# Two-layer graph network on one core: 15 columns of layer 0 fetched row by row from SyncE, and a new order of the last products

### Which function is being tuned?

```python
h = jnp.maximum(_layernorm(x, axis=-1), 0.0)
# layer 0 (edge_src, edge_trg are the two rows of edge_index)
neighbors = h[edge_trg]
neighbors_repr = jax.nn.relu(neighbors @ fc_w + fc_b)
agg = jnp.maximum(jax.ops.segment_max(neighbors_repr, edge_src, num_segments=n_nodes), 0.0)
x = x + jnp.concatenate([h, agg], axis=1) @ weights_matrix
h = jnp.maximum(_layernorm(x, axis=-1), 0.0)
# layer 1
msg = jax.nn.relu(jnp.concatenate([h[src], edge_attr], axis=-1) @ W_msg + b_msg)
summed = jax.ops.segment_sum(msg, dst, num_segments=n)
...
```

### What was edited?

SyncE gets a `SideRows` object in layer 0 as well: a column's 128 node numbers are brought to one partition, and over 24 groups SyncE reads them into registers and issues one 512-byte transfer per row. Where such a column is used, GpSimd issues three gathers instead of four. Registers for the next group are loaded after this group's rows, ahead of the wait and store of this group; layer 1 takes the same order and loads 5 or 6 registers a group instead of 16 every third. The node rows for the own product have one buffer instead of two and are loaded two groups later. For the last group TensorE issues `expand(g - 1)` ahead of `turn(g)`.

```diff
@@ -878,7 +878,7 @@
         self.numbers = ctx.enter_context(nc.sbuf_tensor(f"side_{name}_numbers", [1, 2, P], I32))
         self.landed, self.numbers_landed = ([semaphore(f"side_{name}_{x}{k}") for k in range(2)]
                                             for x in ("landed", "numbers_landed"))
-        self.loaded = None
+        self.loaded = []
 
     def take_numbers(self, queue, i):
 
@@ -887,27 +887,41 @@
         queue.dma_start(self.numbers[0:1, i % 2, :], self.mem.index[n][:, c + J - 1:c + J]
                         ).then_inc(self.numbers_landed[i % 2], 16)
 
-    def fetch(self, queue, engine, g, until_used):
-
+    def portion(self, g):
+
+        if g < 0:
+            return None
         i = max(k for k, start in enumerate(self.starts) if start <= g)
         after = g - self.starts[i]
-        if i + 1 < len(self.starts) and g == self.starts[i + 1] - 1:
-            self.take_numbers(queue, i + 1)
         if after >= P // SIDE_LOAD * self.every:
-            return
-        if after == 0:
-            queue.wait_ge(self.numbers_landed[i % 2], (i // 2 + 1) * 16)
-            if i >= 2:
+            return None
+        first, part = after // self.every * SIDE_LOAD, after % self.every
+        return i, first + SIDE_LOAD * part // self.every, first + SIDE_LOAD * (part + 1) // self.every
+
+    def load(self, queue, engine, g):
+
+        mine = self.portion(g)
+        if mine:
+            i, r0, r1 = mine
+            if g == self.starts[i]:
+                queue.wait_ge(self.numbers_landed[i % 2], (i // 2 + 1) * 16)
+            _, self.loaded = self.nc.values_load_multi_w_load_instructions(
+                self.numbers[0:1, i % 2, r0:r1], engines=(engine,), min_val=0, max_val=self.s.nodes - 1,
+                skip_runtime_bounds_check_because="a node's number, which the reference itself indexes with")
+
+    def fetch(self, queue, g, until_used):
+
+
+        mine = self.portion(g)
+        if mine:
+            i, r0, r1 = mine
+            if g == self.starts[i] and i >= 2:
                 until_used(queue, next(u for u, k in self.uses.items() if k == i - 2))
-        first, part = after // self.every * SIDE_LOAD, after % self.every
-        if part == 0:
-            _, self.loaded = self.nc.values_load_multi_w_load_instructions(
-                self.numbers[0:1, i % 2, first:first + SIDE_LOAD], engines=(engine,), min_val=0,
-                max_val=self.s.nodes - 1,
-                skip_runtime_bounds_check_because="a node's number, which the reference itself indexes with")
-        for r in range(SIDE_LOAD * part // self.every, SIDE_LOAD * (part + 1) // self.every):
-            queue.dma_start(self.rows[first + r:first + r + 1, i % 2, :], self.table[bass.ds(self.loaded[r], 1), :]
-                            ).then_inc(self.landed[i % 2], 16)
+            for r, number in zip(range(r0, r1), self.loaded):
+                queue.dma_start(self.rows[r:r + 1, i % 2, :], self.table[bass.ds(number, 1), :]
+                                ).then_inc(self.landed[i % 2], 16)
+        if g + 2 in self.starts[1:]:
+            self.take_numbers(queue, self.starts.index(g + 2))
 
     def wait_landed(self, eng, g):
 
@@ -967,6 +981,10 @@
 
         def sb(name, shape, dt=F32):
             return ctx.enter_context(nc.sbuf_tensor("e0_" + name, shape, dt))
+
+        def column_of(g):
+
+            return (first, g * J) if g < first.groups else (second, (g - first.groups) * J)
 
         landed, h_turned, z_ready, stored = sems("landed"), sems("h_turned"), sems("z_ready", J), sems("stored")
         hT_ready = sems("hT_ready", 2)
@@ -975,11 +993,19 @@
             semaphore(f"second_{x}") for x in ("unpacked", "index_made", "segments_made", "mask_made", "dst_made"))
         rows = sb("rows", [P, CH, J, D])
         hT = sb("hT", [P, 2, J, P])
-        node_h, node_hT = sb("node_h", [P, 2, 4, D]), sb("node_hT", [P, 4, P])
+        node_h, node_hT = sb("node_h", [P, 4, D]), sb("node_hT", [P, 4, P])
         h_loaded = sems("h_loaded", 2)
         nodes_turned, node_hT_ready, own_ready, own_added = (
             semaphore(f"e0_{x}") for x in ("nodes_turned", "node_hT_ready", "own_ready", "own_added"))
         best = sb("best", [P, CH, J, H])
+
+        def place_of(g):
+            edges, c = column_of(g)
+            return edges.n, c
+
+        gap = (first.groups, first.groups)
+        by_sync = SideRows(nc, ctx, semaphore, s, mem, "sync0", 3, 3, mem.h_dram, place_of, s.groups, gap)
+        sides = (by_sync,)
         turned = [ctx.enter_context(nc.psum_tensor(f"e0_turned{k}", [P, J, P], F32)) for k in range(2)]
         z = [ctx.enter_context(nc.psum_tensor(f"e0_z{j}", [P, H], F32)) for j in range(J)]
         beside = ctx.enter_context(nc.psum_tensor("e0_beside", [P, 512], F32))
@@ -1009,10 +1035,6 @@
             until = min(sum(between_groups(s, n) for n in range(g + 1)), first_step + SORT_PORTIONS)
             return max(0, until - max(first_step, until - between_groups(s, g)))
 
-        def column_of(g):
-
-            return (first, g * J) if g < first.groups else (second, (g - first.groups) * J)
-
         @block.gpsimd
         def _(pool):
             for g in range(s.groups):
@@ -1020,7 +1042,7 @@
                 if g == first.groups:
                     pool.wait_ge(index_made, 1)
                 reach(pool, h_turned[ch], g // CH)
-                for j in range(J):
+                for j in range(J - any(g in side.uses for side in sides)):
                     pool.indirect_dma_start(rows[:, ch, j, :], None, mem.h_dram,
                                             bass.IndirectOffsetOnAxis(mem.index[edges.n][:, c + j:c + j + 1], 0)
                                             ).then_inc(landed[ch], 16)
@@ -1091,16 +1113,23 @@
             dve.wait_ge(scanned, s.columns)
             dve.tensor_copy(mem.final[1][:], best[:, (s.groups - 1) % CH, J - 1, :])
 
+        def until_turned(eng, g):
+            eng.wait_ge(h_turned[g % CH], g // CH + 1)
+
         @block.tensor
         def _(pe):
             work = beside_on_tensor(pe)
 
             def turn(g):
                 ch, k = g % CH, g % 2
-                pe.wait_ge(landed[ch], (g // CH + 1) * (16 * J))
+                pe.wait_ge(landed[ch], gathers_until(sides, g) * 16)
                 reach(pe, hT_ready[k], g // 2)
+                source = [rows[:, ch, j, :] for j in range(J)]
+                for side in sides:
+                    if g in side.uses:
+                        source[J - 1] = side.wait_landed(pe, g)
                 for j in range(J):
-                    t = pe.transpose(turned[k][:, j, :], rows[:, ch, j, :], mem.ident)
+                    t = pe.transpose(turned[k][:, j, :], source[j], mem.ident)
                 t.then_inc(h_turned[ch], 1)
 
             def expand(g):
@@ -1113,14 +1142,16 @@
                         next(work, None)
 
             for g in range(s.groups):
+                if g == s.groups - 1:
+                    expand(g - 1)
                 turn(g)
-                if g:
+                if 0 < g < s.groups - 1:
                     expand(g - 1)
                 for u, first_tile, tiles in unit_at(g, 1):
                     pe.wait_ge(h_loaded[u % 2], (u // 2 + 1) * 16)
                     reach(pe, own_added, u)
                     for t in range(tiles):
-                        mm = pe.transpose(search.bank[:, t * P:(t + 1) * P], node_h[:, u % 2, t, :], mem.ident)
+                        mm = pe.transpose(search.bank[:, t * P:(t + 1) * P], node_h[:, t, :], mem.ident)
                     mm.then_inc(nodes_turned, 1)
                 for u, first_tile, tiles in unit_at(g, 3):
                     pe.wait_ge(node_hT_ready, u + 1)
@@ -1164,18 +1195,24 @@
         def _(sp):
             def load_nodes(u):
                 first_tile, tiles = units[u]
-                reach(sp, nodes_turned, u - 1)
-                sp.dma_start(node_h[:, u % 2, 0:tiles],
+                reach(sp, nodes_turned, u)
+                sp.dma_start(node_h[:, 0:tiles],
                              mem.h_dram[first_tile * P:(first_tile + tiles) * P, :].rearrange("(t p) d -> p t d", p=P)
                              ).then_inc(h_loaded[u % 2], 16)
 
             load_nodes(0)
+            by_sync.take_numbers(sp, 0)
+            by_sync.load(sp, mybir.EngineType.SP, 0)
             for g in range(s.groups):
                 ch, (edges, c) = g % CH, column_of(g)
+                if g == first.groups - 2:
+                    sp.wait_ge(index_made, 1)
+                by_sync.fetch(sp, g, until_turned)
+                by_sync.load(sp, mybir.EngineType.SP, g + 1)
                 sp.wait_ge(scanned, (g + 1) * J)
                 sp.dma_start(run_rows(mem.best_dram[edges.n][0:edges.rows, :], edges.columns)[:, c * H:(c + J) * H],
                              best[:, ch].rearrange("p j h -> p (j h)")).then_inc(stored[ch], 16)
-                for u, first_tile, tiles in unit_at(g, 0):
```

(5 more changed lines are left out.)

### Where does the old version spend its time?

One profiled execution on the slowest core, in us unless ns is written; L12 is line 12 of the kernel. 1 busy time (PEld: TensorE's weight loads), 2 busy tenths in 40 slices (PEclk: granted clock), 3 DMA queues, 4 the chain that ended last, 5 costly groups with the idle time before them and its releaser, 6 DMA issues. The chain is left out here.

```text
span 4580.7 us, 56005 instructions
## 1 busy us (share of the span) xinstructions
PE 3426.8 (75%) x14280; PEld 2072.5 (45%) x14280; DVE 2565.1 (56%) x5766; ACT 1297.6 (28%) x3466; POOL 3265.1 (71%) x3435
## 2 busy tenths in 40 slices
PE   1299898888999999998676666666666666666755
PEld 0144444444444444444665444444444444444433
DVE  8799988887666666666564333333333333333337
ACT  7232222212222222222464222222222222222224
POOL 0277777777777777776775777777777777777766
PEclk9999999999999999999898888889889888888875
DMA  4177777776777777777785555555555555555544
GB/s 130 57 271 271 275 272 273 273 272 249 265 262 262 262 265 263 264 264 257 210 247 172 163 160 159 161 160 161 158 161 161 159 159 162 159 162 160 157 121 133
DMA packets 377092, 933.12 MB, mean 204 GB/s; under 512 B 87166, under 2 KB 155558, under 8 KB 326728
## 3 DMA queue, kind: packets, MB, share of 16 engines
q1 hardware_dynamic: 199192, 562.76, 34.3%
q0 software_dynamic: 118784, 263.15, 21.5%
q10 hardware_dynamic: 58800, 103.64, 6.2%
HBM read 389.92 MB, written 539.28 MB: 203 GB/s over the span
## 5 line engine op out<-in xcount | busy, mean ns | idle before, releaser
L1024 POOL DMA_INDIRECT e_rows<-h_dram,index x1564 | 1483.1, 948 | 664.0 <-issue 476.3
L1340 POOL DMA_INDIRECT e_rows<-message_dram,index x1548 | 1461.7, 944 | 500.0 <-issue 471.8
L1111 PE MATMUL e_z<-fc_w,e_hT 128*128 128x512 f32 x3128 | 1435.8, 600 | 4.4 <-ACT e_hT L1147 2.7
L1074 DVE SCALAR_TENSOR_TENSOR e_best<-e_best,mask,e_z 128x512 f32<-128x512 f32 x1564 | 1168.1, 747 | 483.6 <-PE e_z L1111 389.0
L1447 DVE SCALAR_TENSOR_TENSOR e_total<-e_total,mask,e_message 128x128 f32<-128x128 f32 x1564 | 544.0, 348 | 1317.9 <-ACT e_message L1417 1267.2
L1387 PE MATMUL e_z<-e_rows,ident_wide 128*128 128x512 f32 x750 | 517.5, 778 | 607.2 <-DMA e_rows<-message_dram,index 606.7
L1111 PEld LDWEIGHTS e_z<-fc_w,e_hT 128*128 128x128 f32 x3128 | 568.2, 193 | 571.6 <-issue 460.8
L1390 PEld LDWEIGHTS e_z<-wm_attr,e_attrT 128*128 128x128 f32 x3128 | 521.3, 237 | 241.6 <-issue 241.6
L1147 ACT COPY e_hT<-e_turned 128x512 f32<-128x512 f32 x391 | 228.7, 585 | 1311.8 <-PE e_turned L1103 1302.0
L1417 ACT ACTIVATE e_message<-e_z 128x512 f32<-128x512 f32 x391 | 227.6, 582 | 1274.3 <-PE e_z L1390 1259.5
L1390 PE MATMUL e_z<-wm_attr,e_attrT 128*128 128x128 f32 x3128 | 517.7, 321 | 0.0
(11 more groups left out here) (184 smaller groups left out, 2391.8 us busy)
## 6 DMA issues: line engine op xcount, KB each, us to landing
best_dram<-e_best SPq DMA_DIRECT2D x391, 1024.0 KB
result_dram<-e_total ACTq DMA_DIRECT2D x391, 256.0 KB
e_attr<-in_edge_attr_dram SPq DMA_DIRECT2D x391, 224.0 KB
side_sync_rows<-message_dram SPq DMA_DIRECT2D x2048, 0.5 KB
e_rows<-h_dram,index POOLq DMA_INDIRECT x1564
e_rows<-message_dram,index POOLq DMA_INDIRECT x1548
e_attr<-in_edge_attr_dram SPq DMA_DIRECT2D x391, 30.0 KB
h_dram<-h SPq DMA_DIRECT2D x14, 448.0 KB
```

What stands on the lines that cost most here:

```text
L1024: pool.indirect_dma_start(rows[:, ch, j, :], None, mem.h_dram, bass.IndirectOffsetOnAxis(mem.index[edges.n][:, c + j:c + j + 1], 0)).then_ ...
L1074: dve.scalar_tensor_tensor(best[:, ch, j, :], state, mem.mask[edges.n][:, c + j:c + j + 1], z[j][:], ALU.add, ALU.max).then_inc(scanned, 1)
L1111: pe.matmul(z[j][:], hT[:, k, j, :], mem.fc_w[:], start=True, stop=True).then_inc(z_ready[j], 1)
L1340: pool.indirect_dma_start(rows[:, ch, j, :], None, mem.message_dram, bass.IndirectOffsetOnAxis(mem.index[BY_DST][:, c:c + 1], 0)).then_inc ...
```

### How fast was the old version?

| | |
|---|---|
| median of three runs (lowest to highest) | 4580.66 us (4578.94 to 4582.88) |
| the profiled execution's own time / its span | 4582.45 us / 4580.7 us |
| busy share of the span: TensorE, VectorE, ScalarE, GpSimd | 75%, 56%, 28%, 71% |
| layer 0 gathers (line 1024): count, busy, mean | 1564, 1483.1 us, 948 ns |
| layer 1 gathers (line 1340): count, busy, mean | 1548, 1461.7 us, 944 ns |
| granted TensorE clock, mean | 0.915 of full speed |

### Did it help?

Change in run time: -0.41%.

| | before | after |
|---|---|---|
| median of seven runs each (lowest to highest) | 4580.52 us (4578.94 to 4582.88) | 4563.06 us (4559.57 to 4563.64) |
| the profiled execution's own time / its span | 4582.45 / 4580.7 us | 4559.57 / 4557.8 us |
| layer 0 gathers: count, busy, first to last start | 1564, 1483.1 us, 198.6 to 2157.1 us | 1549, 1469.8 us, 198.8 to 2139.6 us |
| end of layer 0's scans (copy of the last column) | 2171.1 us | 2152.3 us |
| layer 1 gathers, first to last start | 2477.6 to 4410.2 us | 2458.3 to 4390.7 us |

The ratio of after to before is 0.9959, 95% interval 0.9949 to 0.9969: 17.5 us less. The profiled execution of after is the fastest of the seven, and that of before lies 1.9 us above its median, so the span is 22.9 us shorter. Of these, 18.8 us are there when layer 0's scans end, and 19.5 at layer 1's last gather.

What follows compares the result with a forecast made beforehand. The prediction took GpSimd's issue of indirect gathers to pace layer 0's edge stage, and gathers to pace layer 1's too. Sum: 4580.7 - 18.8 (15 gathers) - 1 (new end order) = 4561 us, range 4552 to 4572.

Steps and rivals of the forecast that it cites:

- GpSimd paces layer 0, and 15 gathers are worth 18.8 us: Layer 0's edge stage: GpSimd issues one gather every 1.253 us; taking 15 away was to save 18.8 us.
- four free buffers were always ahead of it: Layer 0's gathers: GpSimd waits for nothing else between them, so four free buffers were said to be always ahead.
- SyncE needs about 2.0 us of a 5.0 us group for the rows, so it fits easily: Layer 0's added row transfers, about 5.3 per group: about 2.0 us of a 5.0 us group, expected to fit.
- rows queue behind the stores and land late: Layer 0's fetched rows land 5.0 us late behind SyncE's 1 MB stores: 56 us, about 4637 us; slower had chance 0.07.
- The new order at the end is worth 0 to 2 us, counted as 1: End of layer 0: the new order should bring little, 0 to 2 us allowed, counted as 1.
- The order of register loads in layer 1 is worth nothing: Layer 1: only the order of register loads changes and gathers pace that stage too; put at zero.

### Why was the prediction right, and which step was mis-sized?

The main cause: in layer 0 GpSimd's issue of gathers sets the pace, one every 1.25 us, and the change takes 15 of 1,564 away. With SyncE's fetch kept and all 1,564 gathers put back, the kernel was as slow as before (ratio 1.0002, 0.9993 to 1.0011); with the 15 gathers removed and nothing fetched, so that 15 columns of the computation were left out, it was as fast as the changed kernel (0.9960, 0.9945 to 0.9976, against 0.9959, 0.9949 to 0.9969).

The steps of the forecast of 4561 us (4580.7 less 18.8 less 1, range 4552 to 4572), for which 4563.06 was measured:

- *GpSimd paces layer 0, and 15 gathers are worth 18.8 us.* Right. Its gathers start 1.254 us apart after the change as well, and it waits for nothing but 0.3 us. (That four free buffers were always ahead of it is more than its waits show; one is enough for it not to wait.) The last gather moved by 17.5 us, from 2157.1 to 2139.6; in the other kernels with the same 15 gathers gone it lay between 2137.7 and 2139.8, a spread of 2 us. That layer 0 ends exactly 18.8 us earlier in the profiled execution is partly luck: 1.2 us of it come from the stretch behind the last gather, which was 12.8 us instead of 14.0 and varies by 0.9 us between kernels with the same code there. What is saved is an engine's issue time, not transfers: the same rows are still moved. The Trainium skill, "DMA: Bandwidth & Descriptors", section "Issuing engines are not separate DMA queues", says that transfers started by any engine run on the same 16 DMA engines, and that starting them from several engines only saves the time to start them, which it calls usually small beside the transfer. The runs agree that the time to start them is what was saved; but here it is not small: 0.94 us of work and a gap of 0.31 us per gather are what the stage takes. No run here shows which DMA engines the row transfers used.
- *SyncE needs about 2.0 us of a 5.0 us group for the rows, so it fits easily.* The conclusion held, the size did not: this is the mis-sized term. The forecast took the 0.38 us of a row from layer 1 and left out the register loads, although the trace of before has them in layer 1 (16 registers in 1.23 us, median of 128 loads). Of the 1799.5 us that SyncE waited for scans in layer 0 before, the changed kernel records 176.0. In layer 0 five rows take 2.85 us and six 3.27 us. With 8 rows a group, SyncE's turn of 5.45 us holds 4.06 us of rows and 0.35 us of store, so 1.04 us go to register loads and gaps (the loads alone: 0.79 us, median). An estimate from these three numbers for the changed kernel is 2.85 + 0.35 + 1.04 = 4.2 us for five rows and 4.7 for six, against 4.96 us a group (1940.8 us over 391 groups). The margin was some 0.5 us, not 3.
- *What would go wrong: rows queue behind the stores and land late.* It did not happen: TensorE waited for them 4.2 us in all. But the danger was real, and by another way than the forecast gave, through SyncE's own time. With 8 rows a group instead of 5 or 6, the kernel took 4781 us, with 169 us of such waits and 365 us in which VectorE waited for stores.
- *The new order at the end is worth 0 to 2 us, counted as 1.* Not seen. With the old order put back alone the ratio to before was 0.9957 (0.9944 to 0.9971), and from the last gather to the last copy it took 13.1 us, within the 12.8 to 13.7 us of the kernels with the new order. In the timelines, products started early only open a gap ahead of the last four scans, 1.52 us: these need the last turn in either order.
- *The order of register loads in layer 1 is worth nothing.* Right for the time: layer 1's gathers span 1932.6 us before and 1932.4 after, and with the old loads put back in both layers the ratio was 0.9958 (0.9942 to 0.9973).

What stays open is 1 to 2 us: the median gain is 17.5 us, the sum was 19.8 us, and layer 0 alone gives 18.8 us in the one execution profiled. In the set of runs with all gathers put back (4578.9 us), the kernels with 15 fewer were 18.7 us faster with nothing fetched, 20.4 us with the old end and 21.1 us with the old register loads. Single runs of the changed kernel differ by 4.1 us, so this can't be settled here.

### What carries over to other kernels?

Where one engine issues transfers without a pause and everything behind it waits, price a change by that engine's start-to-start time and count what it no longer issues; other engines' savings near the end were worth nothing here. When work is moved to an idle engine, add up that engine's whole turn in the new place (each transfer as it runs next to what is already issued there, plus register loads and gaps), and compare it with the pace. At 5 to 6 rows a group the move gained 17.5 us; at 8 rows it lost 197.6 us against the kernel before.

### What did the runs show of the hardware?

The same 512-byte transfer with its address in a register takes SyncE longer right behind a 1 MB store: five rows took 1.91 us when they began 3.5 us after the store, and 2.85 us when they began 0.54 us after it. The first is from the kernel with the old register loads, and it is the rule there: between 1200 and 2000 us, 54 batches of five rows that followed a register load took 1.94 us on average, and 54 that followed a store directly 2.85 us. The register loads themselves are longer in that place: 16 registers took 2.89 us behind the store in layer 0 and 1.23 us in layer 1 (medians of 120 and 127 loads). What in the store holds SyncE up is not shown. Single issues reached 1141 ns in layer 0, with a median of 263, against 250 at most and a median of 228 in layer 1. The source view of the changed kernel shows both:

```profile
L921 SPq DMA_DIRECT2D side_sync_rows<-message_dram x2048: 224/228/250, 2461.6 to 4338.0; - x187
...
L921 SPq DMA_DIRECT2D side_sync_rows<-h_dram x1920: 224/263/1141, 201.9 to 2119.4; - x192
```

Recorded waits are a poor measure of SyncE's slack. In layer 1 its recorded waits for TensorE fell from 374.3 us to 23.4 with 5 or 6 registers loaded in every group, and were 374.4 us again with 16 in every third. The records of the register loads grew by as much: from 128 of 1.23 us (median) to 384 of 1.33 us, about 350 us by an estimate from the medians. That need not be work: in layer 0, 5 or 6 registers took 1.33 us in the changed kernel, and 8 took 0.79 us in the kernel with 8 rows a group, where SyncE was behind. So part of such a record is probably waiting; the time of the kernel did not change either way.
